# The feature interaction of a recommender tower as two 64-row halves of the TensorE array

## The chip, the cores and the metric

The kernel runs on one core of one Trainium2 chip. The metric is the time of one execution on the device, in microseconds; the median of three runs of the kernel before is given, and later versions are compared with it on the same chip.

## What is computed

For each of 512 rows of `ids`, 39 embedding rows of 16 float32 values are gathered (e, 512 x 39 x 16). Two compressed-interaction layers follow, then a small perceptron:

```python
z1 = einsum('bmd,bnd->bdmn', e, e)          # all pairs of fields, for each of 16 d
X1 = einsum('bdp,po->bod', z1, W0)          # 128 outputs
z2 = einsum('bmd,bnd->bdmn', e, X1)         # 39 x 128 pairs
X2 = einsum('bdp,po->bod', z2, W1)          # 128 outputs
z  = concat([X1.sum(d), X2.sum(d)])         # 256 values a row
h  = relu(concat([z, dense_ctx]) @ W_top1 + b_top1)
h  = relu(h @ W_top2 + b_top2)
y  = h @ W_top3
```

Since X2 is summed over d, the kernel forms z[b, m, n] = sum over d of e[b, m, d] * X1[b, n, d] first (the "interaction", with a column of ones as a fortieth m, which gives X1's own sum) and applies W1 to that.

## The kernel before

The batch is cut into four tiles of 128 rows. A tile has 128 x 16 = 2048 columns (a row of the batch and a d), cut into four groups of 512 columns (`q`, 16 in all). A group is four blocks (`j`) of 128 columns, and a block is 16 d times 8 batch rows (`BB`), which stand on the 128 partitions when the block is turned.

Every engine has its own program in the order in which the code issues it; semaphores join them. Around a group the work is this:

- GpSimd gathers embedding rows for a tile; ScalarE copies them three times over into `ext` (`extend_early`, `extend_late`); PE turns `ext` (`turn_tile`, L646); ScalarE and VectorE copy the result to `turned` (`take_turned`, L340); DMAs on SP's queue lay shifted rows of it out as `left` and `right`.
- VectorE multiplies `right` by `left` (`multiply`, L503 and L508), and PE's layer 1 (`layer1`, L659) contracts each product, 117 or 78 rows, with `wr` in four chunks (`i`) for each group, four matmuls for each of its one or two shifted copies; ScalarE takes the finished X1 to `x1_sb` (L380), 128 columns of a block on the partitions.
- PE turns the group's e (`turn_e`, L667: four transposes of 39 rows), and VectorE spreads it into `diag` (`spread`, L518): for block j, batch row b and field m, the value of e stands on the 16 partitions of b and zero on all others, by a product with the mask `own`. So one matmul of `x1_sb` (128 partitions, 128 columns) with `diag` (128 partitions, 8 x 40 = 320 columns) sums over d for eight batch rows apart (`interact`, L675).
- ScalarE copies that to `z_sb` (`take_z`, L387), and `layer2` (L685) applies W1 once a tile is full, in parts of six fields. `hidden1`, `hidden2`, `output` (L694, L695, L702, L709) are the perceptron.

A float32 matmul is two matmul instructions, each with a weight load of its own; this text calls such an instruction a pass. In PE's program a group's two pairs of interactions stand behind layer 1's chunks 1 and 2 of the next group, and e's turn behind chunk 3. The last group's interactions stand together, in the tail (L798), ahead of a whole `layer2`.

The outputs of L646, L667 and L675 go to a ring of three PSUM banks in the order of `turn_entries`: for a group z0, z1, z2, z3, e. An entry waits until the one three places before it has been taken, so z3 waits for ScalarE's copy of z0, and e for that of z1:

```python
    out = out + (tile[q // GROUPS + 1] if turns_first(q) else []) + (z[q - 1] if q else []) + e[q]
```

Of the kernel before, what the change touches and what calls it, by code (L numbers as in the profile page):

```python
# [12 lines left out]
P = 128  # L13
B, NF, D, O = 512, 39, 16, 128
# [10 lines left out]
GB = COLS // D  # L25
BB = P // D
SUB = GB // BB
MX = NF + 1
SELS = KT + 1
GS = TILES * GROUPS  # L30
# [11 lines left out]
TURNED = R + BACK  # L42
# [36 lines left out]
def turns_first(q):  # L79

    return q % GROUPS == GROUPS - 1 and q < GS - 1
# [5 lines left out]
def layer2_part(c):  # L87
    t, i = c // (GROUPS * CHUNKS) - 1, c % (GROUPS * CHUNKS) - (CHUNKS + 1)
    if t < 0 or t == TILES - 1 or i < 0:
        return None  # L90
    m0 = i * L2_SHARE
    return (t, m0, min(m0 + L2_SHARE, NF)) if m0 < NF else None
# [6 lines left out]
def turn_entries():  # L99
    tile = [[("tile", t, b) for b in range(4)] for t in range(TILES)]  # L100
    e = [[("e", q, 0)] for q in range(GS)]
    z = [[("z", q, j) for j in range(SUB)] for q in range(GS)]
    out = tile[0]
# [10 lines left out]
def cin_tower(nc, A, out):  # L114
    ctx = ExitStack()
    with ctx:
        def sb(name, shape, dt=F32):
            return ctx.enter_context(nc.sbuf_tensor(name, shape, dt))

        def sem(name):  # L120
            return ctx.enter_context(nc.semaphore(name))
# [12 lines left out]
        ident = sb("ident", [P, P])  # L134
        sel = sb("sel", [NF, SELS, P], BF16)
        pick = sb("pick", [NF, WIN], BF16)
        own = sb("own", [P, BB])
        shift = sb("shift", [NF, R])
        onehot = sb("onehot", [P, SELS, WIN], BF16)
        wr = sb("wr", [R, KT, O])  # L140
# [13 lines left out]
        turned = [there[0:TURNED, :, :] for there in turned_room]  # L154
# [2 lines left out]
        right_all = sb("right", [P, NR * 2, COLS])  # L157
        right = [right_all[:, 2 * p:2 * p + 2, :] for p in range(NR)]
        x1_sb = [sb(f"x1_sb{p}", [P, SUB, O]) for p in range(2)]
        diag = [sb(f"diag{p}", [P, SUB, BB, MX]) for p in range(2)]  # L160
        z_all = sb("z_sb", [P, 2, MX, TILE])
        z_sb = [z_all[:, p] for p in range(2)]
        look_first = sb("look_first", [LOOK_P, 1], I32)
# [41 lines left out]
        def turn_bank(*entry):  # L205
            return ps_turn[turn_order.index(entry) % 3]

        def x_bank(q):
            return ps_x[q % 2]
# [45 lines left out]
        s_diag = sem("s_diag")  # L255
        s_z = sem("s_z")
        s_z_sb = sem("s_z_sb")
# [79 lines left out]

        def take_turned(copy, t, b):

            return copy(turned[t % 2][:, :, :].rearrange("r g (j d b) -> r d (g j) b", d=D, b=BB)[:, b * 4:(b + 1) * 4, :, :],  # L340
                        turn_bank("tile", t, b)[0:TURNED, :].rearrange("r (d n b) -> r d n b", d=4, b=BB))

        @block.scalar
        def _(act):
# [33 lines left out]
            def take_x1(q):  # L378
                act.wait_ge(s_l1, (q + 1) * CHUNKS)
                nc.scalar.copy(x1_sb[q % 2][:, :, :],  # L380
                               x_bank(q)[:, :].rearrange("p (j o) -> p j o", j=SUB)).then_inc(s_x1, 1)

            def take_z(q, j):
                act.wait_ge(s_z, q * SUB + j + 1)
                t, g = divmod(q, GROUPS)
                b0 = g * GB + j * BB
                nc.scalar.copy(z_sb[t % 2][:, :, b0:b0 + BB].rearrange("n m b -> n b m"),  # L387
                               turn_bank("z", q, j)[:, 0:BB * MX].rearrange("n (b m) -> n b m", m=MX)).then_inc(s_z_sb, 1)

            def take_r2(t):  # L390
                act.wait_ge(s_r2, t + 1)
# [13 lines left out]
            def take_y(t):  # L405
                act.wait_ge(s_y, t + 1)
                nc.scalar.copy(y_sb[:, t * TILE:(t + 1) * TILE], ps_mlp[0:1, 0:TILE]).then_inc(s_y_sb, 1)
# [35 lines left out]
            for q in range(GS):  # L443
                for i in range(CHUNKS):
                    c = q * CHUNKS + i
# [24 lines left out]
            take_y(TILES - 2)  # L470
            for j in range(SUB):
                take_z(GS - 1, j)
# [12 lines left out]
        def _(dve):  # L485
# [26 lines left out]
            def spread(q, j):  # L512
                if j == 0:
                    dve.wait_ge(s_m, q + 1)
                if q >= 2:
                    dve.wait_ge(s_z, (q - 2) * SUB + j + 1)
                e_m = turn_bank("e", q, 0)[:, j * NF:(j + 1) * NF].unsqueeze(1)
                nc.vector.tensor_tensor(diag[q % 2][:, j, :, 0:NF], e_m.to_broadcast([P, BB, NF]),  # L518
                                        own[:, :].unsqueeze(2).to_broadcast([P, BB, NF]),
                                        ALU.mult).then_inc(s_diag, 1)  # L520

            def add_ctx(t):
# [28 lines left out]
            def take_look(t):  # L551
                dve.wait_ge(s_look, t + 1)
                for n, f in enumerate(look):
# [6 lines left out]
            dve.wait_ge(s_look_first, 1)  # L560
            nc.vector.tensor_copy(look_first_f[:, :], look_first[:, :]).then_inc(s_ids_f, 1)
            dve.wait_ge(s_ident, 16)
            nc.vector.tensor_reduce(own[:, :], ident[:, :].rearrange("p (d c) -> p c d", c=BB), mybir.AxisListType.X,
                                    ALU.add).then_inc(s_own, 1)
            dve.wait_ge(s_own, 1)
            for p in range(2):
                nc.vector.tensor_copy(diag[p][:, :, :, NF:MX],
                                      own[:, :].unsqueeze(1).unsqueeze(3).to_broadcast([P, SUB, BB, 1]),
                                      ).then_inc(s_ones, 1)
            dve.wait_ge(s_ps_onehot, 1)  # L570
            nc.vector.tensor_copy(onehot[:, :, :], ps_onehot[:, 0:SELS * WIN].rearrange("p (k f) -> p k f", f=WIN),
# [36 lines left out]
            for q in range(GS):  # L608
                for i in range(CHUNKS):
                    c = q * CHUNKS + i  # L610
# [12 lines left out]
            for j in range(SUB):  # L623
                spread(GS - 1, j)

        @block.tensor
        def _(pe):
            def take_turn(*entry):
                e = turn_order.index(entry)
                if e >= 3:  # L630
                    kind, n, j = turn_order[e - 3]
                    if kind == "tile":
                        pe.wait_ge(s_turned_d if j % 2 else s_turned_a, 2 * n + j // 2 + 1)
                    elif kind == "e":
                        pe.wait_ge(s_diag, (n + 1) * SUB)
                    else:
                        pe.wait_ge(s_z_sb, n * SUB + j + 1)
                return turn_bank(*entry)
# [29 lines left out]
                                               ident[0:NF, 0:NF])  # L668
                last.then_inc(s_m, 1)

            def interact(q, j):
                if j == 0:
                    pe.wait_ge(s_x1, q + 1)
                pe.wait_ge(s_diag, q * SUB + j + 1)
                nc.tensor.matmul(take_turn("z", q, j)[:, 0:BB * MX], x1_sb[q % 2][:, j, :],  # L675
                                 diag[q % 2][:, j, :, :].rearrange("p b m -> p (b m)"),
                                 start=True, stop=True).then_inc(s_z, 1)

            def layer2(t, m0, m1):
                if m0 == 0:  # L680
# [52 lines left out]
            for k in range(SELS):  # L733
                last = nc.tensor.matmul(ps_onehot[:, k * WIN:(k + 1) * WIN], sel[:, k, :], pick[:, :],
                                        start=True, stop=True)
# [4 lines left out]
            for m in range(M1):  # L740
                nc.tensor.matmul(bank[m][:, :], wt1_ctx[:, m * P:(m + 1) * P], ctx_t[:, :],  # L741
                                 start=True, stop=True).then_inc(s_ctx, 1)
# [5 lines left out]
            for e in range(2 * KT):  # L748
                k2 = e // 2
                r = P if k2 < KT - 1 else REM  # L750
                pe.wait_ge(s_place, e + 1)
                for k in range(KT):
                    last = nc.tensor.matmul(ps_place[k // 2][:, k % 2].rearrange("r h o -> r (h o)"),  # L753
                                            place[e % 3][0:r, k * R:(k + 1) * R],
                                            w0_parts[0:r, k2, :, :].rearrange("p h o -> p (h o)"),
                                            start=(e == 0 and k % 2 == 0),
                                            stop=(e == 2 * KT - 1 and (k % 2 == 1 or k == KT - 1)))
# [12 lines left out]
            for q in range(GS):  # L770
                for i in range(CHUNKS):
                    c = q * CHUNKS + i
                    layer1(c)
                    if i == 0 and turns_first(q):
                        turn_tile(q // GROUPS + 1)
                    if q == 1 and i == 0:
                        look_up(1)
                    if q > 0 and 1 <= i < 3:
                        interact(q - 1, 2 * i - 2)
                        interact(q - 1, 2 * i - 1)  # L780
                    if i == 3:
                        turn_e(q)
                    part = layer2_part(c)
                    if part:
                        layer2(*part)
                    if i == 1 and mlp_tile(q) is not None:
                        hidden1(mlp_tile(q))
                    if i == 3 and mlp_tile(q) is not None:
                        hidden2(mlp_tile(q))
                    if i == 1 and q > 0 and mlp_tile(q - 1) is not None:  # L790
                        output(mlp_tile(q - 1))
            t = TILES - 1
# [1 line left out]
            for m in range(M1 - 1):  # L794
                nc.tensor.matmul(ps_last1[m], wt1_ctx[:, w1_part[m]], ctx_t[:, t * TILE:B], start=True, stop=False)
            output(TILES - 2)
            for j in range(SUB):
                interact(GS - 1, j)  # L798
            nc.tensor.matmul(ps_last1[M1 - 1], wt1_ctx[:, w1_part[M1 - 1]], ctx_t[:, t * TILE:B], start=True, stop=False)
            layer2(t, 0, NF)  # L800
            for m in range(M1):
# [4 lines left out]
            for m in range(M2):  # L806
                for c in range(M1):
                    if m == 0:
                        pe.wait_ge(s_h1_sb, TILES - 1 + c + 1)
                    last = nc.tensor.matmul(ps_last2[m][:, 0:TILE], wt2[:, c, m * P:(m + 1) * P], h1_sb[:, c, :],  # L810
                                            start=(c == 0), stop=(c == M1 - 1))
                last.then_inc(s_h2, 1)
            for c in range(M2):
                pe.wait_ge(s_h2_sb, TILES - 1 + c + 1)
                last = nc.tensor.matmul(ps_last_y[0:1, 0:TILE], wt3[:, c:c + 1], h2_sb[:, c, :],
                                        start=(c == 0), stop=(c == M2 - 1))
# [120 lines left out]
```

## Time and profile before

| | |
|---|---|
| median of 3 runs | 272.35 us (271.48 to 272.65) |
| profiled execution | 273.25 us, of which the span is 271.2 us |
| PE matmul busy | 247.2 us, 91% of the span |
| PE weight loads busy | 221.2 us, 82% |
| VectorE busy | 135.9 us, 50% |
| ScalarE busy | 95.2 us, 35% |
| GpSimd busy | 135.9 us, 50% |
| interaction matmuls (L675) | 128 passes, 40.3 us |
| mean granted clock of PE | 0.937 |

Times in rows count from the span's start. Matmuls are pipelined, so their rows overlap: what a pass costs is read from the distance between the starts of groups of passes, not from the duration of a row. Weight loads (PEld) overlap matmuls (PE). A wait is put down to the last semaphore that came.

### The profile page before, as it was taken

Reading aid. Unit: us, or ns where it says so; the run is one execution under the profiler, and the core shown is the slowest. Engines: PE = TensorE matmul, PEld = TensorE weight load, DVE = VectorE, ACT = ScalarE, POOL = GpSimd, SP = SyncE. Lnnn points to the kernel's source line nnn. Section 1 sums busy time; section 2 is a strip of 40 time slices with the busy share of each in tenths; the row PEclk is TensorE's granted clock in tenths of the full one; section 3 lists DMA queues with packets and bytes.
Section 4 is the critical chain, followed back from the end, with each engine's and each line's share of the span. In section 5 each row is a group of like instructions: output and inputs, shape, how many; then the busy total and the mean of one; then the engine's idle time right before and its main releaser. Section 6 shows DMA issues by size and latency. Waiting matters only on the chain.

```text
span 271.2 us, 4680 instructions
## 1 busy us (share of the span) xinstructions
PE 247.2 (91%) x1912; PEld 221.2 (82%) x1912; DVE 135.9 (50%) x208; ACT 95.2 (35%) x164; POOL 135.9 (50%) x143
## 2 busy tenths in 40 slices
PE   4559893789998989999999999999999999999997
PEld 4426882479997978999989899998988999999695
DVE  1757896349785356845144854613285717043000
ACT  2337033101347254331636333137163422223403
POOL 4777777778777777777777777740000000000000
PEclk9965896558999999999999999999999999999999
DMA  4595000277773177773016767500377760000000
GB/s 139 125 370 184 7 6 9 50 221 224 206 213 85 43 235 226 224 217 93 9 29 206 208 208 225 160 7 0 97 225 233 227 213 2 0 2 0 0 2 0
DMA packets 22524, 33.43 MB, mean 123 GB/s; under 512 B 5344, under 2 KB 8805, under 8 KB 22376
## 3 DMA queue, kind: packets, MB, share of 16 engines
q1 hardware_dynamic: 18088, 32.01, 37.3%
q0 software_dynamic: 4416, 1.14, 4.3%
q8 instruction: 15, 0.25, 0.4%
q14 instruction: 5, 0.04, 0.0%
HBM read 6.53 MB, written 0.00 MB: 24 GB/s over the span
## 4 chain that ended last, share of the span: by engine, by line
PE 71%; POOL 11%; DMA 6%; ACT 5%; issue 4%; SPq 1%; DVE 1%
PE bank L659 34%; PE bank L685 13%; POOL emb L333 11%; PE bank L675 11%; PE bank L646 4%; PE bank L702 2%; DMA left<-turned 2%; ACT ext L349 2%; PE bank L667 2%; ACT z_sb L387 2%; DMA right<-turned 2%; DMA emb<-in_tbl,ids 1%; SPq L298 1%; DMA ids<-in_ids 1%; DVE turned L340 1%
## 5 line engine op out<-in xcount | busy, mean ns | idle before, releaser
L333 POOL DMA_INDIRECT emb<-in_tbl,ids x138 | 135.5, 982 | 43.9 <-issue 41.8
L659 PE MATMUL bank<-wr,right 117*128 117x128 f32 x768 | 96.2, 280 | 1.3 <-DVE right L508 1.3
L659 PEld LDWEIGHTS bank<-wr,right 117*128 117x128 f32 x768 | 93.0, 196 | 4.1 <-DVE right L508 1.9
L508 DVE TENSOR_TENSOR right<-right,bank 117x1024 f32<-117x1024 f32 x48 | 58.0, 1215 | 21.9 <-DMA right<-turned 21.9
L387 ACT COPY z_sb<-bank 128x320 f32<-128x320 f32 x64 | 39.9, 722 | 58.2 <-PE bank L675 58.2
L518 DVE TENSOR_TENSOR diag<-bank,own 128x312 f32<-128x312 f32 x64 | 26.4, 474 | 50.2 <-PE bank L667 50.2
L675 PE MATMUL bank<-diag,x_sb 128*128 128x320 f32 x128 | 40.3, 436 | 1.3 <-ACT z_sb L387 1.3
L685 PEld LDWEIGHTS bank<-z_sb,w 128*128 128x128 f32 x312 | 37.5, 192 | 2.7 <-ACT z_sb L387 0.6
L685 PE MATMUL bank<-z_sb,w 128*128 128x128 f32 x312 | 39.1, 277 | 0.4 <-ACT z_sb L387 0.4
L675 PEld LDWEIGHTS bank<-diag,x_sb 128*128 128x128 f32 x128 | 21.5, 190 | 7.8 <-issue 3.1
L376 ACT COPY bank<-left 117x512 f32<-117x512 f32 x15 | 8.9, 592 | 41.2 <-DMA left<-turned 41.2
L349 ACT COPY ext<-emb 128x1536 f32<-128x1536 f32 (+1 forms) x8 | 14.3, 1800 | 14.8 <-DMA emb<-in_tbl,ids 14.8
L659 PE MATMUL bank<-wr,prod 78*128 78x128 f32 x128 | 18.6, 291 | 0.9 <-DVE prod L503 0.9
L503 DVE TENSOR_TENSOR prod<-turned,bank 78x512 f32<-78x512 f32 x16 | 10.9, 679 | 15.7 <-ACT bank L376 13.4
L659 PEld LDWEIGHTS bank<-wr,prod 78*128 78x128 f32 x128 | 16.3, 200 | 2.8 <-issue 2.5
L646 PE MATMUL bank<-ident,ext 128*123 128x128 f32 x64 | 9.9, 318 | 6.7 <-ACT ext L364 6.7
L753 PE MATMUL bank<-w_parts,place 128*117 128x256 f32 (+1 forms) x98 | 14.5, 303 | 1.1 <-DVE place L536 0.9
L380 ACT COPY x_sb<-bank 128x512 f32<-128x512 f32 x16 | 9.3, 584 | 17.3 <-PE bank L659 15.3
L646 PEld LDWEIGHTS bank<-ident,ext 128*123 128x123 f32 x64 | 9.1, 221 | 7.3 <-issue 7.3
L753 PEld LDWEIGHTS bank<-w_parts,place 128*117 128x117 f32 (+1 forms) x98 | 13.1, 193 | 2.4 <-DVE place L536 1.1
L536 DVE TENSOR_TENSOR place<-onehot,bank 128x819 fp32r<-128x819 bf16 (+1 forms) x14 | 13.5, 999 | 2.5 <-PE bank L753 2.5
L741 PE MATMUL bank<-ctx_t,wt_ctx 16*128 16x512 f32 x8 | 7.2, 1076 | 4.8 <-DMA b<-in_b 4.8
(70 smaller groups left out, 142.1 us busy)
## 6 DMA issues: line engine op xcount, KB each, us to landing
right<-turned SPq DMA_DIRECT2D x96, 234.0 KB
left<-turned SPq DMA_DIRECT2D x45, 78.0 KB
w<-in_w SPq DMA_DIRECT2D x1, 2496.0 KB, 9.3
emb<-in_tbl,ids POOLq DMA_INDIRECT x138, 2.4
wt<-in_wt SPq DMA_DIRECT2D x2, 512.0 KB
z_sb<-in_tbl SPq DMA_DIRECT2D x9, 62.5 KB
right<-in_w SPq DMA_DIRECT2D x1, 448.0 KB, 3.0
right<-in_w_mirror SPq DMA_DIRECT2D x1, 448.0 KB, 5.5
```

Source lines behind the costliest of these rows:

```text
L333: nc.gpsimd.indirect_dma_start(out=emb[:, t % NE, f * D:(f + 1) * D], out_offset=None, in_=A[f"tbl_{f}"], in_offset=bass.IndirectOffsetOnA ...
L349: nc.scalar.copy(thrice[:, :, :, f0:f1], fields[:, :, f0:f1].unsqueeze(1).to_broadcast([P, 3, D, f1 - f0]),).then_inc(s_ext, 1)
L387: nc.scalar.copy(z_sb[t % 2][:, :, b0:b0 + BB].rearrange("n m b -> n b m"), turn_bank("z", q, j)[:, 0:BB * MX].rearrange("n (b m) -> n b m ...
L503: nc.vector.tensor_tensor(prod0[q % 2][:, :], turned[t % 2][0:ROWS0, g, :], ps_left[q % 2][0:ROWS0, :], ALU.mult).then_inc(s_prod, 1)
L508: nc.vector.tensor_tensor(right[rc % NR][0:R], right[rc % NR][0:R], ps_left[q % 2][0:R, :].unsqueeze(1).to_broadcast([R, 2, COLS]), ALU.mu ...
L518: nc.vector.tensor_tensor(diag[q % 2][:, j, :, 0:NF], e_m.to_broadcast([P, BB, NF]), own[:, :].unsqueeze(2).to_broadcast([P, BB, NF]), ALU ...
L536: last = nc.vector.tensor_tensor(to.rearrange("p (k i m) -> p k i m", k=STEP, i=3), windows(onehot[0:r, a, :], BACK, (0, STEP), (STEP, 3), ...
L646: last = nc.tensor.transpose(ps[0:TURNED, d * TILE:(d + 1) * TILE], ext[:, b * 4 + d, :], ident[:, :])
L659: last = nc.tensor.matmul(x[:, j * O:(j + 1) * O], prod[:, j * P:(j + 1) * P], wr[0:r, k, :], start=(k == 0 and j == 0), stop=(k == KT - 1 ...
L675: nc.tensor.matmul(take_turn("z", q, j)[:, 0:BB * MX], x1_sb[q % 2][:, j, :], diag[q % 2][:, j, :, :].rearrange("p b m -> p (b m)"), start ...
L685: last = nc.tensor.matmul(ps_mlp[:, 0:TILE], w1[:, field(m), :], z_sb[t % 2][:, m, :], start=(m == 0), stop=(m == NF - 1))
L753: last = nc.tensor.matmul(ps_place[k // 2][:, k % 2].rearrange("r h o -> r (h o)"), place[e % 3][0:r, k * R:(k + 1) * R], w0_parts[0:r, k2 ...
```

## The change

The interaction of a block is done in two halves. Rows 0 to 63 of the partitions hold 16 d of four batch rows, rows 64 to 127 those of the other four. Each half is a matmul of its own over 64 rows with a `diag` of 4 x 40 = 160 columns, and the two write different banks. A pair of blocks (j, j+1) is now one call: the upper halves of both go to one bank, the lower halves of both to the other, so the number of banks, of copies by ScalarE and of their elements stays (4 of 320 a group). `own` and `diag` shrink to four batch rows, `spread` writes 156 columns in place of 312, and `take_turned` and `take_z` order the columns accordingly.

```diff
+HALVES = 2
+HB = BB // HALVES
+HP = P // HALVES
...
-        diag = [sb(f"diag{p}", [P, SUB, BB, MX]) for p in range(2)]
+        diag = [sb(f"diag{p}", [P, SUB, HB, MX]) for p in range(2)]
...
-            return copy(turned[t % 2][:, :, :].rearrange("r g (j d b) -> r d (g j) b", d=D, b=BB)[:, b * 4:(b + 1) * 4, :, :],
-                        turn_bank("tile", t, b)[0:TURNED, :].rearrange("r (d n b) -> r d n b", d=4, b=BB))
+            return copy(turned[t % 2][:, :, :].rearrange("r g (j d b) -> r d (g j) b", d=D, b=HB)[:, b * 4:(b + 1) * 4, :, :],
+                        turn_bank("tile", t, b)[0:TURNED, :].rearrange("r (d n b) -> r d n b", d=4, b=HB))
...
-                b0 = g * GB + j * BB
-                nc.scalar.copy(z_sb[t % 2][:, :, b0:b0 + BB].rearrange("n m b -> n b m"),
-                               turn_bank("z", q, j)[:, 0:BB * MX].rearrange("n (b m) -> n b m", m=MX)).then_inc(s_z_sb, 1)
+                n, h = divmod(j, HALVES)
+                b0 = g * GB + n * 2 * BB
+                nc.scalar.copy(z_sb[t % 2][:, :, b0:b0 + 2 * BB].rearrange("n m (i h b) -> n h i b m", i=2, h=HALVES)[:, h],
+                               turn_bank("z", q, j)[:, 0:BB * MX].rearrange("n (i b m) -> n i b m", i=2, m=MX)).then_inc(s_z_sb, 1)
...
-                    dve.wait_ge(s_z, (q - 2) * SUB + j + 1)
+                    dve.wait_ge(s_z, (q - 2) * SUB + j // 2 * 2 + 2)
...
-                nc.vector.tensor_tensor(diag[q % 2][:, j, :, 0:NF], e_m.to_broadcast([P, BB, NF]),
-                                        own[:, :].unsqueeze(2).to_broadcast([P, BB, NF]),
+                nc.vector.tensor_tensor(diag[q % 2][:, j, :, 0:NF], e_m.to_broadcast([P, HB, NF]),
+                                        own[:, :].unsqueeze(2).to_broadcast([P, HB, NF]),
...
-            def interact(q, j):
-                if j == 0:
+            def interact(q, n):
+
+                if n == 0:
                     pe.wait_ge(s_x1, q + 1)
-                pe.wait_ge(s_diag, q * SUB + j + 1)
-                nc.tensor.matmul(take_turn("z", q, j)[:, 0:BB * MX], x1_sb[q % 2][:, j, :],
-                                 diag[q % 2][:, j, :, :].rearrange("p b m -> p (b m)"),
-                                 start=True, stop=True).then_inc(s_z, 1)
+                z = [take_turn("z", q, 2 * n + h) for h in range(HALVES)]
+                for i in range(2):
+                    j = 2 * n + i
+                    pe.wait_ge(s_diag, q * SUB + j + 1)
+                    for h in range(HALVES):
+                        rows = slice(h * HP, (h + 1) * HP)
+                        last = nc.tensor.matmul(z[h][:, i * HB * MX:(i + 1) * HB * MX], x1_sb[q % 2][rows, j, :],
+                                                diag[q % 2][rows, j, :, :].rearrange("p b m -> p (b m)"), start=True, stop=True)
+                        if i == 1:
+                            last.then_inc(s_z, 1)
...
-                        interact(q - 1, 2 * i - 2)
-                        interact(q - 1, 2 * i - 1)
+                        interact(q - 1, i - 1)
```

PE's program at the third group (q = 2), before. L659 is layer 1 (eight matmuls a chunk: `right` products), L675 the interaction, L667 the turn of e; `s_diag` is VectorE's spread, `s_z_sb` ScalarE's copy of a z bank, `s_x1` its copy of X1:

```order
L659 MATMUL bank<-wr,right 128x128 [waits s_prod]
L659 MATMUL bank<-wr,right 128x128 x7
L675 MATMUL bank<-diag,x_sb 128x320 [waits s_z_sb,s_diag,s_x1]
L675 MATMUL bank<-diag,x_sb 128x320 [waits s_z_sb,s_diag]
L659 MATMUL bank<-wr,right 128x128 [waits s_prod]
L659 MATMUL bank<-wr,right 128x128 x7
L675 MATMUL bank<-diag,x_sb 128x320 [waits s_diag]
L675 MATMUL bank<-diag,x_sb 128x320 [waits s_z_sb,s_diag]
```

The same place of the change; its lines are L666 for layer 1 and L688 for the interaction:

```order
L666 MATMUL bank<-wr,right 128x128 [waits s_prod]
L666 MATMUL bank<-wr,right 128x128 x7
L688 MATMUL bank<-diag,x_sb 128x160 [waits s_z_sb,s_diag,s_x1]
L688 MATMUL bank<-diag,x_sb 128x160
L688 MATMUL bank<-diag,x_sb 128x160 [waits s_diag]
L688 MATMUL bank<-diag,x_sb 128x160
L666 MATMUL bank<-wr,right 128x128 [waits s_prod]
L666 MATMUL bank<-wr,right 128x128 x7
L688 MATMUL bank<-diag,x_sb 128x160 [waits s_diag,s_z_sb]
L688 MATMUL bank<-diag,x_sb 128x160
L688 MATMUL bank<-diag,x_sb 128x160 [waits s_diag]
L688 MATMUL bank<-diag,x_sb 128x160
```

Two matmuls of 320 columns became four of 160 at each place, and the wait for a z copy (`s_z_sb`), which in the second pair stood at its last matmul, now stands at its first. Everything else on PE keeps its place.

## Rows read from the trace of the kernel before

**Rows 1.** The page: busy time and share, and PE's granted clock in 40 slices.
```profile
PE 247.2 (91%) x1912; PEld 221.2 (82%) x1912; DVE 135.9 (50%) x208; ACT 95.2 (35%) x164; POOL 135.9 (50%) x143
...
PEclk9965896558999999999999999999999999999999
```
**Rows 2.** The page: the chain that ended last, by engine and by line.
```profile
PE 71%; POOL 11%; DMA 6%; ACT 5%; issue 4%; SPq 1%; DVE 1%
PE bank L659 34%; PE bank L685 13%; POOL emb L333 11%; PE bank L675 11%; PE bank L646 4%; PE bank L702 2%; DMA left<-turned 2%; ACT ext L349 2%; PE bank L667 2%; ACT z_sb L387 2%; DMA right<-turned 2%; DMA emb<-in_tbl,ids 1%; SPq L298 1%; DMA ids<-in_ids 1%; DVE turned L340 1%
```
**Rows 3.** Groups by form: count | busy us, mean ns | idle before.
```profile
L675 PE MATMUL bank<-diag,x_sb 128*128 128x320 f32 x128 | 40.3, 436 | 1.3 <-ACT z_sb L387 1.3
...
L518 DVE TENSOR_TENSOR diag<-bank,own 128x312 f32<-128x312 f32 x64 | 26.4, 474 | 50.2 <-PE bank L667 50.2
```
**Rows 4.** Pieces of the chain, 168 to 182 us: start, us on the chain.
```profile
171.58 1.53 PE bank L685 x12
...
175.34 1.79 PE bank L659 x16
177.13 1.08 PE bank L675 x4
```
**Rows 5.** Timeline of PE and its weight loads around e's turn: start, us.
```profile
183.59 1.95 PE L659 MATMUL bank<-wr,right 117*128 117x128 f32 x16
185.47 0.44 PE L667 MATMUL bank<-ident,turned 39*128 39x39 f32 x4
185.84 0.94 PE L685 MATMUL bank<-z_sb,w 128*128 128x128 f32 x6
186.61 1.06 PE L659 MATMUL bank<-wr,prod 78*128 78x128 f32 x8
...
185.47 0.32 PEld L667 LDWEIGHTS bank<-ident,turned 39*128 39x128 f32 x4
...
186.50 0.97 PEld L659 LDWEIGHTS bank<-wr,prod 78*128 78x128 f32 x8
```
**Rows 6.** L667's weight loads: ns min/median/max.
```profile
L667 PEld LDWEIGHTS bank<-ident,turned x64: 134/139/142, 65.5 to 249.0; 39*128 39x128 f32 x64
```
**Rows 7.** Timeline of the tail.
```profile
249.17 2.05 PE L702 MATMUL bank<-h_sb,wt 128*128 128x128 f32 x16
...
251.15 0.93 PE L795 MATMUL bank<-ctx_t,wt_ctx 16*128 16x128 f32 x6
...
252.01 0.60 PE L709 MATMUL bank<-h_sb,wt 128*1 128x128 f32 x4
...
252.54 2.47 PE L675 MATMUL bank<-diag,x_sb 128*128 128x320 f32 x8
...
253.38 2.35 ACT L387 COPY z_sb<-bank 128x320 f32<-128x320 f32 x4 [0.48 <-PE bank L675]
...
255.78 2.39 PE L685 MATMUL bank<-z_sb,w 128*128 128x128 f32 x19 [0.37 <-ACT z_sb L387]
```
**Rows 8.** Weight loads from 251.0 us: to 251.3, and to 251.2.
```profile
251.15 0.29 PEld L795 LDWEIGHTS bank<-ctx_t,wt_ctx 16*128 16x128 f32 x2
...
251.15 0.18 PEld L795 LDWEIGHTS bank<-ctx_t,wt_ctx 16*128 16x128 f32 x1
```
**Rows 9.** Timeline at two waits of a group's fourth interaction.
```profile
105.54 0.30 PEld L675 LDWEIGHTS bank<-diag,x_sb 128*128 128x128 f32 x2 [0.35 <-issue]
...
197.38 0.30 PEld L675 LDWEIGHTS bank<-diag,x_sb 128*128 128x128 f32 x2 [0.73 <-issue]
...
198.02 1.95 PE L659 MATMUL bank<-wr,right 117*128 117x128 f32 x16
```
**Rows 10.** Timeline ahead of the second tile's turn.
```profile
83.28 1.28 ACT L387 COPY z_sb<-bank 128x320 f32<-128x320 f32 x2 [1.59 <-PE bank L675]
...
88.22 2.05 PE L646 MATMUL bank<-ident,ext 128*123 128x128 f32 x16 [1.19 <-ACT ext L364]
```
**Rows 11.** PE's waits: us in total, times, longest.
```profile
PE bank L675 <- ACT z_sb L387: 1.3, 2, 1.0
```

More of the change, by code:

```diff
@@ L136, in cin_tower @@
         pick = sb("pick", [NF, WIN], BF16)
-        own = sb("own", [P, BB])
+        own = sb("own", [P, HB])
         shift = sb("shift", [NF, R])
@@ L562, in _ @@
             dve.wait_ge(s_ident, 16)
-            nc.vector.tensor_reduce(own[:, :], ident[:, :].rearrange("p (d c) -> p c d", c=BB), mybir.AxisListType.X,
+            nc.vector.tensor_reduce(own[:, :], ident[:, :].rearrange("p (d c) -> p c d", c=HB), mybir.AxisListType.X,
                                     ALU.add).then_inc(s_own, 1)
@@ L567, in _ @@
                 nc.vector.tensor_copy(diag[p][:, :, :, NF:MX],
-                                      own[:, :].unsqueeze(1).unsqueeze(3).to_broadcast([P, SUB, BB, 1]),
+                                      own[:, :].unsqueeze(1).unsqueeze(3).to_broadcast([P, SUB, HB, 1]),
                                       ).then_inc(s_ones, 1)
@@ L796, in _ @@
             output(TILES - 2)
-            for j in range(SUB):
-                interact(GS - 1, j)
+            for n in range(SUB // 2):
+                interact(GS - 1, n)
             nc.tensor.matmul(ps_last1[M1 - 1], wt1_ctx[:, w1_part[M1 - 1]], ctx_t[:, t * TILE:B], start=True, stop=False)
```

## The prediction

> **What bounds the kernel now.** I read the page's busy shares first, then the chain of waits, then the groups of instructions by form, then the timeline around the lines that the diff touches. TensorE (PE) is busy 91% of the span, and its granted clock stands at 9 tenths or more from the eleventh slice on (68 us) [rows 1]: 2.4 GHz, the higher of its two levels. VectorE is busy 50%. The chain that ended last runs over PE for 71% and over GpSimd, DMA and ScalarE for most of the rest, in the list of its pieces mainly before 57 us [rows 2]. So from there on, what lengthens a stretch of PE's program lengthens the kernel, and what VectorE saves is hidden under PE. The changed matmul (L675) is 64 matmuls of two passes each (x128 counts passes), 40.3 us of rows, 11% of the chain [rows 2, 3].
>
> **Prices that rows give.** A pass over 320 columns costs 0.27 us (four in 1.08), one over 128 columns 0.112 us (sixteen in 1.79) [rows 4]. Both fit a stream of 0.84 to 0.87 ns a column, so a pass of 160 columns takes 0.135 us. Before, a pair of interactions is four passes: 1.08 us. After, it is eight passes of 160 columns: also 1.08 us one after another, and less only if the passes of the two halves run side by side.
>
> The price that the change adds is the change of array shape. Layer 1 before and behind uses 117 or 78 rows; the halves use 64. The kernel already has such changes: the transposes of e (39 rows), the context matmuls (16 rows) and the output (1 column). Take e at 185.47 [rows 5]. The sixteen passes before it began at 183.59 and should have made room at 183.59 + 16 x 0.112 = 185.38; e begins at 185.47, 0.09 late. Its four weight loads of 0.14 [rows 6] are over after 0.32, so they stand 0.06 apart, and four would take 0.25; layer 2 starts 0.37 later: 0.12 more. Layer 2's six passes then take 0.77, not 0.67: 0.10. Together 0.31 us for going and coming back. Another e shows the last part in the chain: the twelve passes behind it take 1.53 us, and 12 x 0.112 is 1.34 [rows 4]. The tail says the same with full loads: L702's sixteen passes take 1.98 (251.15 less 249.17) and not 1.79, and L795's six take 0.86 (252.01 less 251.15) and not 0.67 [rows 7]; each stretch between two changes of shape pays 0.19: 0.10 because its first weight load isn't hidden, 0.09 because PE runs empty before the next shape's first load. The sign of it in a row is where weights and matmul start: 0.11 apart where the shape stays (186.50 and 186.61), together where it changes (185.47 and 185.47) [rows 5]. The Trainium skill (TensorEngine Tiling (Array Packing), Key Properties) says that changing the tiling mode, not merely the tile, drains TensorE. By that rule the trace agrees, with 0.19 us for each change.
>
> So each pair of interactions now enters and leaves the 64-row shape: 2 x 0.19 = 0.39 us, 32 times, where before it paid nothing.
>
> **What side-by-side can give back.** The passes of a pair, in program order: a, b (upper half of j), c, d (lower half of j), a', b', c', d' (the same for j+1). Two passes of one half can't overlap: the best is b with c, d with a', b' with c', since PE begins passes in order. That is five steps of 0.135 in place of eight: 0.69 us. But every pass has its own 128-column weight load, and two such loads stand 0.11 us apart even right behind a change of shape (0.29 for two of 0.18 [rows 8]). Four prices for a pair:
> - loads of the two halves at once, streams overlapped: 0.69 + 0.39 = 1.08, no gain, no loss;
> - streams overlapped, loads one at a time (0.107): the starts fall at 0, 0.136, 0.214, 0.350, 0.428, 0.564, 0.642, 0.778; 0.78 + 0.135 + 0.39 = 1.30, a loss of 0.22;
> - each load begins only with the pass before it, as all rows of before have it: last start at 0.865, 1.39, a loss of 0.31;
> - nothing overlaps: 8 x 0.135 + 0.39 = 1.47, a loss of 0.39.
> No row of before has two halves of the array at work at once, so this is the unknown. I take the second: the nearest rows have loads one at a time [rows 8], and it lies between the ends.
>
> **Where it counts.** 32 pairs. Two are the tail. Three wait for a ScalarE copy: z's bank comes from a ring of three and the fourth z of a group needs the first one's copy; before, only the last interaction waited (three times; two of them are 105.54 and 197.38), now the whole pair does. At 197.38 the next layer-1 pass came 0.64 us behind the release (198.02) [rows 9]; now 0.11 + 0.78 + 0.135 + 0.19 = 1.21: +0.57 each, 1.7 us. Two of these stand behind a turn of tiles, and the loss of the pair ahead of them vanishes in the wait, whose end ScalarE's copy of the left rows sets. One pair, that before 83.28, starts a chain over its z copies and ScalarE's long copies to `ext` to the transposes at 88.22, for which PE sat idle 1.19 us [rows 10]. Its copies began 0.74 behind the pair's start; now b' is whole after 0.09 + 0.11 + 0.56 + 0.135 + 0.20 of latency, 1.09, both copies then follow at once: +0.35 to +0.4. The other 24 pairs cost 0.22: 5.4 us.
>
> Tail: the first interaction starts at 252.54, copies follow at 253.38, layer 2 at 255.78 [rows 7]. Now the first z is whole only with b' (0.11 + 0.56 + 0.135 + 0.20, 1.0), copied in 0.59, which releases the second pair at about 254.18; again 1.0, then two copies, 1.18: layer 2 at about 256.4, +0.6. Sum 5.4 + 1.7 + 0.4 + 0.6 = 8.1 us on the profiled 273.25, that is 281.4; against the median of the runs (272.35, 0.9 lower) **280.5 us**, 3% slower.
>
> **At no cost.** The spread on VectorE: 64 instructions of 312 columns, 474 ns each [rows 3], become 156 columns, perhaps 0.27 us. 13 us less, but hidden by PE's own work: PE's waits for an interaction name ScalarE's z copies and no spread [rows 11]. Without that cover each spread would gain 0.2, which I exclude for that row. The z copies (320 elements) and the turned copies (512) keep their sizes; their inner runs go from 8 to 4 values. My bounds for that are nothing and 0.1 us a turned copy, of which four lie in the path at each of four turns; half of them hide behind each other, so under 1 us. I take nothing, the likelier end for a copy whose long strides stay. What ScalarE has queued behind a z copy (h1, the next `ext`) comes later by the same tenths; where that reaches PE it is counted above.
>
> **Rivals.**
> 1. The loads of both halves run together. 24 pairs cost nothing; the three waits cost 0.34 each, the chain 0.2, the tail 0.3: +1.5, **273.9 us**, 0.6% slower. For it: distinct rows of the array. Against: nothing in the trace. The Trainium skill (TensorE: Matmul & The Clock Gate, Part 3) tells of matmuls in different row groups starting about 4 ns apart, and of loads pulled ahead for a row group that isn't in use. By that rule it would be this rival.
> 2. Little or no overlap (0.31 to 0.39 a pair): +10.6 to +13.2, **283 to 285.6**. For it: every load in the trace starts with the pass before. Against: the halves write banks of their own and share no operand, so nothing in the code ties one to the other.
> 3. Short loads: weights of 64-row tiles load as fast as e's transposes (0.06 apart). Then a pair costs 0.69 + 0.31 = 1.00, -0.08 x 24 = -1.9, plus 1.1 at waits and tail: **271.5**, no change. Against: L795's loads, 16 rows, stand 0.11 apart, not 0.06 [rows 8].
> 4. Faster: the drain is not paid around these pairs (hidden behind the other half, or not asked for by this shape), with full overlap. A pair falls to 0.69: -0.39 x 24 = -9.4, +1.0 at waits and tail: **264**. It decides if going and coming back costs under about 0.33 us a pair and loads run together. Against: e's transposes and the stretches of the tail paid it [rows 5, 7].
>
> **How the numbers follow.** Forecast 0.38, rival 1 0.23, rival 2 0.17, rival 3 0.11, rival 4 0.11. A measurement here can tell about 0.5% (1.4 us) from no change. Rival 1 lies on that edge (a quarter of it within), rival 3 mostly within, a fifth of it faster: faster 0.13, same 0.14, slower 0.73. The range drops rival 4, a part of 3 and the worst of 2: 272.0 to 285.5.
>
> **What would show it.** In the new profile: the weight load of a pair's first pass starts with its matmul, not 0.11 ahead (switch paid); the time from a pair's first pass to layer 1 or 2 behind it: 1.1 us (full load), 0.9 (rival 1), 1.3 (no overlap); PE's idle before the second pair at the three places; VectorE's busy time down 10 us or more with no effect. I'd be wrong if a pair takes clearly under 1.08 in all, or if the chain leaves PE.

## The result

The change ran in 270.87 us (median of 20 runs, 268.79 to 273.81), the kernel before in 271.99 us (20 runs, 270.80 to 274.98): a ratio of 0.9944, 95% interval 0.9919 to 0.9969. A second series on another chip gave 0.9924 (0.9886 to 0.9961). It is 0.6 to 0.8% faster. (Ratios here and below compare means over undisturbed runs alone, so they can differ by some tenths of a per cent from the quotient of the medians.) The forecast was 280.5 us and 3% slower; the sign was wrong, and the time lies below the range.

The page of the changed kernel (profiled execution 271.43 us, span 269.6), beside [rows 1, 3]. First busy time, granted clock in 40 slices, then groups by form:

```profile
PE 243.0 (90%) x2040; PEld 220.5 (82%) x2040; DVE 125.9 (47%) x208; ACT 96.1 (36%) x164; POOL 135.5 (50%) x143
...
PEclk9955995759999979999999999999999999999799
...
L525 DVE TENSOR_TENSOR diag<-bank,own 128x156 f32<-128x156 f32 x64 | 16.0, 311 | 48.2 <-PE bank L674 48.1
L688 PE MATMUL bank<-diag,x_sb 64*128 64x160 f32 x256 | 26.1, 322 | 2.9 <-issue 2.9
```

The interaction's rows fell from 40.3 to 26.1 us. VectorE lost 10 us. The granted clock shows two slices of 7 tenths that the kernel before hasn't: the 15th (94 to 101 us) and the 38th (249 to 256 us).

How a pair looks now. The chain behind the last turn of tiles (start, us on the chain): sixteen passes of layer 1, the pair, then two passes of the perceptron (L708), the first work in the full shape again:

```profile
188.51 1.79 PE bank L666 x16
190.29 0.74 PE bank L688 x8
191.04 0.42 PE bank L708 x2
191.46 0.22 PE bank L709 x2
```

and the timeline from 190.15 to 190.24 (start, us, form, count of passes begun up to 190.24): layer 1's last two passes, then the first weight loads and matmuls of the pair:

```profile
189.91 0.39 PE L666 MATMUL bank<-wr,right 117*128 117x128 f32 x2
...
190.22 0.19 PEld L688 LDWEIGHTS bank<-diag,x_sb 64*128 64x128 f32 x2
190.22 0.41 PE L688 MATMUL bank<-diag,x_sb 64*128 64x160 f32 x2
```

Eight passes take 0.74 us. Two matmul passes, and two weight loads, have begun within 0.02 us of each other: the halves load together and stream together, and all eight passes go in four steps of 0.135: 0.54, and with 0.11 for the first load and 0.09 ahead of the next shape 0.74. It isn't the five steps or more that I had counted. The change of shape is there as well: weights and matmul start together, at 190.22, where the two last passes ahead made room at 189.91 + 2 x 0.112 = 190.13 (0.09 late), and L708's two passes take 0.42 in place of the 0.22 that such a pair costs.

### The profile page after: what moved, and what is told of

The parts are those of the page before. It is cut to its first block, busy times and chain, and to the rows that moved or that the text cites. A ratio compares the mean times of both kernels' runs of the same rounds, so it can differ in the third digit from the quotient of the medians.

```text
span 269.6 us, 4920 instructions
## 1 busy us (share of the span) xinstructions
PE 243.0 (90%) x2040; PEld 220.5 (82%) x2040; DVE 125.9 (47%) x208; ACT 96.1 (36%) x164; POOL 135.5 (50%) x143
## 4 chain that ended last, share of the span: by engine, by line
PE 75%; POOL 11%; issue 5%; ACT 4%; DMA 3%; DVE 1%; SPq 0%
PE bank L666 38%; PE bank L699 15%; POOL emb L339 11%; PE bank L688 9%; PE bank L653 4%; PE bank L716 2%; PE bank L674 2%; ACT ext L355 2%; DMA right<-turned 2%; PE bank L708 1%; PE bank L709 1%; DMA emb<-in_tbl,ids 1%; DMA ids<-in_ids 1%; ACT z_sb L394 1%; PE bank L823 1%
## 5 line engine op out<-in xcount | busy, mean ns | idle before, releaser
L666 PE MATMUL bank<-wr,right 117*128 117x128 f32 x768 | 99.2, 285 | 2.4 <-DVE right L515 2.4
L666 PEld LDWEIGHTS bank<-wr,right 117*128 117x128 f32 x768 | 93.5, 199 | 5.4 <-DVE right L515 2.7
L394 ACT COPY z_sb<-bank 128x320 f32<-128x320 f32 x64 | 40.7, 738 | 59.7 <-PE bank L688 59.7
L699 PE MATMUL bank<-z_sb,w 128*128 128x128 f32 x312 | 42.0, 289 | 0.9 <-ACT z_sb L394 0.9
L699 PEld LDWEIGHTS bank<-z_sb,w 128*128 128x128 f32 x312 | 38.1, 199 | 3.4 <-issue 2.1
L525 DVE TENSOR_TENSOR diag<-bank,own 128x156 f32<-128x156 f32 x64 | 16.0, 311 | 48.2 <-PE bank L674 48.1
L688 PE MATMUL bank<-diag,x_sb 64*128 64x160 f32 x256 | 26.1, 322 | 2.9 <-issue 2.9
L688 PEld LDWEIGHTS bank<-diag,x_sb 64*128 64x128 f32 x256 | 18.4, 186 | 7.0 <-issue 3.6
L382 ACT COPY bank<-left 117x512 f32<-117x512 f32 x15 | 8.9, 591 | 40.3 <-DMA left<-turned 38.0
L666 PE MATMUL bank<-wr,prod 78*128 78x128 f32 x128 | 18.6, 290 | 0.9 <-DVE prod L510 0.9
L666 PEld LDWEIGHTS bank<-wr,prod 78*128 78x128 f32 x128 | 16.3, 200 | 2.1 <-issue 1.7
```

Source lines behind the costliest of these rows:

```text
L394: nc.scalar.copy(z_sb[t % 2][:, :, b0:b0 + 2 * BB].rearrange("n m (i h b) -> n h i b m", i=2, h=HALVES)[:, h], turn_bank("z", q, j)[:, 0:B ...
L666: last = nc.tensor.matmul(x[:, j * O:(j + 1) * O], prod[:, j * P:(j + 1) * P], wr[0:r, k, :], start=(k == 0 and j == 0), stop=(k == KT - 1 ...
L688: last = nc.tensor.matmul(z[h][:, i * HB * MX:(i + 1) * HB * MX], x1_sb[q % 2][rows, j, :], diag[q % 2][rows, j, :, :].rearrange("p b m -> ...
L699: last = nc.tensor.matmul(ps_mlp[:, 0:TILE], w1[:, field(m), :], z_sb[t % 2][:, m, :], start=(m == 0), stop=(m == NF - 1))
```

## The experiments

A number that serves as a ruler: from the start of layer 1's sixteen passes ahead of this pair to the perceptron's third pass. In the change it is 191.46 - 188.51 = 2.95 us.

**Another order of the four matmuls (e1).** Both matmuls of the upper half stand ahead of both of the lower half, so that no passes of different halves are neighbours except in the middle.

```diff
-                for i in range(2):
-                    j = 2 * n + i
-                    pe.wait_ge(s_diag, q * SUB + j + 1)
-                    for h in range(HALVES):
-                        rows = slice(h * HP, (h + 1) * HP)
+                pe.wait_ge(s_diag, q * SUB + 2 * n + 2)
+                for h in range(HALVES):
+                    rows = slice(h * HP, (h + 1) * HP)
+                    for i in range(2):
+                        j = 2 * n + i
```

> The change with the four matmuls of a pair in another order: upper half of j, upper half of j+1, then lower half of j, lower half of j+1. Theory N (passes of matmuls that stand next to each other in the program and lie in different halves start together): only the second and third matmul meet, six steps of 0.136 us in place of four, so 1.02 us from a pair's first pass to the next work where the change has 0.744, and 7 to 8 us more than the change in all, about 278. Theory Q (the engine picks passes of both halves freely out of its queue): 0.744 stays, about 271. The recorded idea (passes start strictly one after the other in program order): seven steps, 1.15 us, about 281.

Measured: 270.32 us, ratio 0.9925 (0.9889 to 0.9961), the same as the change. Its chain at the same pair:

```profile
188.08 1.79 PE bank L666 x16
189.87 0.75 PE bank L688 x8
190.62 0.42 PE bank L708 x2
191.03 0.22 PE bank L709 x2
```

and its timeline from 189.75 to 189.81, read as above:

```profile
189.80 0.41 PE L688 MATMUL bank<-diag,x_sb 64*128 64x160 f32 x2
```

0.75 us, and two passes have begun within 0.02 us of each other at the start of the pair. Passes of one half don't run together (e2, next), so these are of the two halves. Of these two orders neither is slower, even where the lower half's first matmul is the third of four: theory Q holds, and the recorded idea of strict order falls. Whether the matmuls are reordered by PE's queue or before they reach it, the trace doesn't tell.

**The same shape without overlap (e2).** Both halves read rows 0 to 63; the lower 64 rows are left out of the sums.

```diff
-                        rows = slice(h * HP, (h + 1) * HP)
+                        rows = slice(0, HP)
```

> The change with both halves read from rows 0 to 63, which leaves the lower rows out of the sums: the same 64-row shape, passes and columns, but nothing can run side by side. If the gain is all overlap: eight steps of 0.136 us, 1.28 us from first pass to the next work (0.744 plus 0.54), 14 to 17 us above the change, about 286. If part of the gain is that 64-row passes are cheap in themselves: nearer to 1.0, under 280.

Measured: 287.45 us, ratio 1.0575 (1.0516 to 1.0633). The chain:

```profile
197.05 1.79 PE bank L666 x16
198.84 1.28 PE bank L688 x8
200.12 0.42 PE bank L708 x2
200.53 0.22 PE bank L709 x2
```

The ruler reads 200.53 - 197.05 = 3.48. Overlap is worth 3.48 - 2.95 = 0.53 us a pair, four steps out of eight, and about 17 us of the kernel (5.75% of 272 lost where the change gained 0.6 to 0.8%), which is 32 times 0.53.

**The same passes without the change of shape (e3).** Each of the four matmuls runs over all 128 rows, and so adds the two batch halves together, which the reference does not.

```diff
-                        rows = slice(h * HP, (h + 1) * HP)
+                        rows = slice(0, P)
```

> The change with each matmul over all 128 rows, so that both batch halves are summed together in each (a wrong sum, same operands and columns): eight passes of 160 columns, no change of shape, no overlap. 1.08 us from first pass to the next, as before. It keeps the change's other parts: the pair waits as a whole, VectorE writes half. Theory W (the wait of the whole pair is what eats the gain, also through PE's clock): idle of 1 us or more before a second pair, a stretch at the lower clock behind it or in the tail, 1.5 to 4 us slower than before. Rival H (the lower clock comes with half-height passes): no new stretch at the lower clock, at most 1.5 us slower.

Measured: 274.31 us, ratio 1.0091 (1.0056 to 1.0126). The chain:

```profile
191.94 1.79 PE bank L666 x16
193.73 1.09 PE bank L688 x8
194.82 0.22 PE bank L708 x2
195.04 0.22 PE bank L709 x2
```

The ruler reads 3.10, and 3.48 with the shape changed and nothing else different: going and coming back costs 0.38 us a pair. The recorded sum had 0.39. The kernel is 2.5 us slower than before although it has the shorter spread: what VectorE saves buys nothing, and the wait of whole pairs costs. Its PE waits 2.3 us at pairs in all, before it was 1.3. Its time lies where theory W had it, but no stretch at the lower clock came behind the waits, as rival H had said.

**The wait alone (e7).** The kernel before, where a pair's first interaction also waits for the second one's bank.

```diff
+                        take_turn("z", q - 1, 2 * i - 1)
                         interact(q - 1, 2 * i - 2)
...
+                if j % 2 == 0:
+                    take_turn("z", GS - 1, j + 1)
                 interact(GS - 1, j)
```

> The kernel before with one thing of the change: a pair's first interaction also waits until the bank of its second one is free. Theory W: 1.5 to 4 us slower than before, PE idle by over 1 us in front of a pair behind the turn of a tile and in the tail, and there a stretch at the lower clock. Rival H: 1 to 1.5 us slower (waits alone), clock as before.

Measured: 273.09 us, ratio 1.0054 (1.0026 to 1.0082), 1.5 us (0.7 to 2.2). PE's waits (us in total, times, longest), beside [rows 11]:

```profile
PE bank L675 <- ACT z_sb L387: 2.2, 3, 1.5
```

The waits are real. But the profile shows no stretch at the lower clock behind 68 us: cost and clock are as rival H had them, and theory W is wrong on the clock in this kernel.

**The first fix: copies ahead of the left rows (e4, e5, e6).** ScalarE takes z0 and z1 first (e4; e5 is that order in the kernel before); e6 also puts the four context matmuls between the tail's two pairs.

```diff
-                    if i == 1 and q < GS - 1:
-                        take_left(q + 1)
-                    if q > 0 and 1 <= i < 3:
-                        take_z(q - 1, 2 * i - 2)
-                        take_z(q - 1, 2 * i - 1)
+                    if q > 0 and i == 1:
+                        take_z(q - 1, 0)
+                        take_z(q - 1, 1)
+                    if i == 1 and q < GS - 1:
+                        take_left(q + 1)
+                    if q > 0 and i == 2:
+                        take_z(q - 1, 2)
+                        take_z(q - 1, 3)
```

> The change itself once more, beside the next three on the same chip: 0.5% faster than before, clock lowered for a stretch behind a waiting pair or in the tail in most executions.

> The change, with ScalarE copying z0 and z1 of a group ahead of the left rows of the next one, not behind. Theory W: the second pairs behind the turns of tiles and at 105 us no longer wait (1.7 us of idle at 94 gone), the lower clock behind them too; 1.5 to 3 us faster than the change, about 268.5. Rival: the left copy comes later and VectorE's products with it, no gain or a loss. Rival H: waits gone but the clock as in the change, under 1 us.

> The kernel before with the same order on ScalarE. Its waits there were 1.3 us in all (one of them in the tail), so 0 to 1 us faster than before. With the one above it gives what the halves are worth without the waits: 3 to 4 us by 26 pairs at 0.142 us.

> As e4, and in the tail the four context matmuls stand between the two pairs of the last group, where PE otherwise waits 1.1 us for the copy of z0. Theory W: another 1 us from the filled gap, up to 1.7 us more if the lower clock of the tail goes: about 266.5. Rival: the tail is bound by ScalarE's four copies, and PE's order there gives under 0.5 us.

| kernel | median us | ratio to before | interval |
|---|---|---|---|
| the change again (a0) | 270.44 | 0.9924 | 0.9886 to 0.9961 |
| e4 | 270.00 | 0.9877 | 0.9815 to 0.9939 |
| e5 (before, same order) | 271.87 | 0.9982 | 0.9948 to 1.0015 |
| e6 | 270.96 | 0.9898 | 0.9840 to 0.9956 |

In e4 the wait at the turn of tiles is gone from the pair and stands a little later, at layer 1's first chunk with `right` products. Timeline of e4 (idle before, and what ended it, in brackets):

```profile
92.05 0.81 PE L691 MATMUL bank<-diag,x_sb 64*128 64x160 f32 x8
...
97.45 2.05 PE L669 MATMUL bank<-wr,right 117*128 117x128 f32 x16 [1.15 <-DVE right L518]
```

and the change at the same pair:

```profile
94.84 0.81 PE L688 MATMUL bank<-diag,x_sb 64*128 64x160 f32 x8 [1.67 <-issue]
95.58 3.49 PE L666 MATMUL bank<-wr,right 117*128 117x128 f32 x16
```

VectorE's product there waited for its DMA, so the next bound behind the first turn of tiles is the arrival of data. The interval of e4 overlaps the change's: 0.4 us gained by the medians, 1.3 by the ratios, not clear of noise, and not 1.5 to 3. Between e4 and e5, which have the same order of copies, lie 1.05%, 2.9 us, near the 3 to 4 that were expected for the halves without the waits. e6 gains nothing that can be measured. In its profile layer 2 of the tail starts no sooner behind the first pair, which starts at 248.84:

```profile
249.59 1.15 PE L813 MATMUL bank<-ctx_t,wt_ctx 16*128 16x128 f32 x8
...
252.80 3.57 PE L702 MATMUL bank<-z_sb,w 128*128 128x128 f32 x16 [1.31 <-ACT z_sb L394]
```

Layer 2 starts there 3.96 us behind the pair, where the change has 252.53 - 248.80 = 3.73: the eight context passes, with changes of shape of their own, take 1.08 us where the gap was 0.82, and ScalarE's last two copies still stand ahead of layer 2. That PE's order gives under 0.5 us there is what the rival had said; that ScalarE's copies alone bind the tail isn't shown.

**The second fix: e's turn beside the pair (e9, e10, e11).** The transposes of e use 39 rows, and the idea is that they count as the same shape as 64. In e9 they stand straight behind the second pair; e10 adds e4's order; e11 makes the same move in the kernel before.

```diff
-                    if i == 3:
+                    if i == 2:
                         turn_e(q)
```

> The change, with the turn of e (39 rows, also a 64-row shape) issued straight behind the second pair of interactions, not behind the next chunk of layer 1. If a change of shape is what costs and two neighbours of one shape share it, each group saves one going and one coming: e's 0.31 us, 15 times, 4 to 5 us less than the change, about 266. Rival: a transpose and a matmul don't share the shape, or the drain belongs to the semaphore waits: within 0.5 us of the change.

> The last one with ScalarE's copies of z0 and z1 ahead of the left rows. By the profile of the version with that order alone the wait behind the first turn of tiles only moves to VectorE's right products, so 0 to 1 us less than the last one, about 265.5.

> The kernel before with the turn of e at the same new place, behind the second pair of interactions, which there run over 128 rows. If the gain of the version with halves and e side by side (2.9% under before) comes from the shared shape, this one has none: e still pays 0.31 us, within 0.5% of before. If it comes from e being turned earlier, this one gains about 2% as well.

| kernel | median us | ratio to before | interval |
|---|---|---|---|
| e9 | 265.09 | 0.9707 | 0.9662 to 0.9752 |
| e10 | 265.90 | 0.9734 | 0.9685 to 0.9783 |
| e11 | 272.06 | 1.0003 | 0.9980 to 1.0025 |

Timeline of e9 at one such place, matmuls and then their weight loads:

```profile
80.18 0.81 PE L688 MATMUL bank<-diag,x_sb 64*128 64x160 f32 x8
80.83 0.38 PE L674 MATMUL bank<-ident,turned 39*128 39x39 f32 x4
81.14 1.05 PE L666 MATMUL bank<-wr,right 117*128 117x128 f32 x7
...
80.18 0.57 PEld L688 LDWEIGHTS bank<-diag,x_sb 64*128 64x128 f32 x8
80.69 0.40 PEld L674 LDWEIGHTS bank<-ident,turned 39*128 39x128 f32 x4
```

e's first load (80.69) runs under the pair's last passes, 0.14 ahead of its matmul (80.83): no drain between them. e's own two changes of shape, 0.31 us by [rows 5], are gone 15 times: 4.6 us. Measured are 2.2 to 2.4% against the change, 5.9 to 6.4 us; where the rest comes from isn't shown. The shape is the cause, not the earlier turn by itself, since e11 gains nothing. e9 beats both kernels; e10's copies ahead of the left rows add nothing to it that can be measured (0 to 1 us was expected).

**Half the work, full shape (e8).** The matmul of each block runs over 128 rows into 160 columns; the other half of each z is left as it lay.

```diff
-                    for h in range(HALVES):
-                        rows = slice(h * HP, (h + 1) * HP)
-                        last = nc.tensor.matmul(z[h][:, i * HB * MX:(i + 1) * HB * MX], x1_sb[q % 2][rows, j, :],
-                                                diag[q % 2][rows, j, :, :].rearrange("p b m -> p (b m)"), start=True, stop=True)
-                        if i == 1:
-                            last.then_inc(s_z, 1)
+                    nc.tensor.matmul(z[i][:, 0:HB * MX], x1_sb[q % 2][:, j, :],
+                                     diag[q % 2][:, j, :, :].rearrange("p b m -> p (b m)"), start=True, stop=True).then_inc(s_z, 1)
```

> The full-row kernel with half of its interaction left out: each block's matmul over 128 rows writes 160 columns (four passes a pair), the other half of each z is left as it lay. No change of shape, and PE waits and idles at least as long as in the change. It asks about the lower clock and the switch's price. 0.54 us from a pair's first pass to the next against 0.744 + 0.20 in the change: about 7 to 9 us under the change. Theory S (the lower clock comes with 64-row passes): PE's time at the lower clock stays as in the kernel before, about 31 us an execution (1 less the mean granted clock, times two, times the span). Theory I (it comes with PE idle in front of waiting pairs): 34 us or more.

Measured: 265.05 us, ratio 0.9665 (0.9592 to 0.9737), from three runs (a fourth took 1083 us and is left out): 2.6% of 272, 7 us, under the change, as expected. By the pair alone it would be more: 0.54 in place of 0.94 is 0.40, over 24 pairs 9.6 us. But e8's PE waits longer than the change's, 4.9 us in place of 2.9 at pairs and 8.4 in place of 6.4 for `ext`. So the 7 us are no full price of the change of shape; that price is the 0.38 of e2 and e3.

**The lower clock.** From every execution's mean granted clock and span one can work out PE's time at the lower level (1.2 GHz), as 2 x (1 - clock) x span. Medians over the runs compared:

| kernel | runs | us at 1.2 GHz | the kernel before in that series | half-height passes | PE's wait at pairs, us (profile) |
|---|---|---|---|---|---|
| e7 | 11 | 30.5 | 30.8 | no | 2.2 |
| e3 | 9 | 30.6 | 30.8 | no | 2.3 |
| e5 | 10 | 30.7 | 30.8 | no | 1.0 |
| e11 | 12 | 27.5 | 30.7 | no | 1.3 |
| the change, both series | 19 and 10 | 33.9 and 34.1 | second: 30.8 | yes | 2.9 and 3.8 |
| e1 | 10 | 34.3 | 30.8 | yes | 2.4 |
| e2 | 5 | 37.7 | 30.8 | yes | 1.5 |
| e4 | 4 | 32.5 | 30.8 | yes | 1.2 |
| e6 | 4 | 35.9 | 30.8 | yes | under 0.5 |
| e9 | 6 | 34.3 | 27.5 | yes | 2.7 |
| e10 | 6 | 34.3 | 27.5 | yes | 0.8 |
| e8 | 3 | 34.2 | 27.5 | no | 4.9 |

The kernel before itself reads 27.5 to 30.8, with 1.3 us of waits at pairs; most of its time at the lower level lies before 68 us [rows 1], where the clock differs from one execution to the next.

In the change's profile the stretches at the lower clock behind 68 us are these (PE busy, weight loads, ..., granted clock 0.72 of 94 to 100 us, and 0.51 of 252.9 to 256.4):

```profile
94.00:100.00 6.00, 5.16 (x32) 4.75 (x33) 2.92 (x3) 3.14 (x6) 4.53 (x5) 0.72 0.73 219
...
252.90:256.40 3.50, 3.50 (x20) 3.50 (x19) 0.00 (x0) 0.00 (x0) 0.00 (x0) 0.51 0.00 0
```

The second stands in layer 2 of the tail, right behind the two pairs between which PE had waited 0.82 us (and then 0.87 for the copies). The row's twenty passes, those at its edges included, would need 2.2 us at 0.112 and took 3.5. The same stretch of the tail can be read off the ends: from layer 2's start to the end of the span, it is 271.2 - 255.78 = 15.42 us before [rows 7] and 269.6 - 252.53 = 17.07 in the change, 1.65 more for the same work. A typical execution has 3 us more at the lower clock, which at half pace is 1.5 us: an estimate, from the two series of the change.

What brings these stretches is open. Granted clock in 40 slices, of e2, e3 and e4 in this order:

```profile
PEclk9966985579997999999999999999999999999999
PEclk9955995559999999999999999999999999999999
PEclk9965996759999999999999999999999999999999
```

e2 and e3 differ in nothing but the rows that their matmuls use. e2, with 64, has a slice of 7 tenths (the 13th, 85 to 92 us) and 37.7 us at the lower level; e3, with 128, has none behind its ninth slice and 30.6 us, although its PE waits longer at pairs. So the half-height passes play a part. They aren't needed: e8 has none, and all three of its executions have 34 us, as theory I had it. And the same waits don't always bring a stretch: in the profiled execution of e4 PE waits 0.82 and 0.87 us at the same two places of the tail, no slice behind the ninth is under 9 tenths, and from layer 2's start to the end it takes 265.0 - 249.60 = 15.4 us, as before. More than that these runs don't settle.

## Why the prediction was wrong

- **The bound.** Right. PE sets the time; 10 us less on VectorE bought nothing (e3, which has the short spread and the whole pair's wait, is no faster than e7, which has the wait alone).
- **The price of a change of shape, 0.39 us a pair.** Right: 0.38 by e3 against e2. The Trainium skill (TensorEngine Tiling (Array Packing), Key Properties) says that changing the tiling mode drains TensorE; the trace agrees, with those 0.38 us for going and coming back.
- **"That is five steps", "since PE begins passes in order", and loads one at a time.** This is the step that failed. Every pass of one half had a partner in the other: four steps, in both orders of the matmuls (e1), with weight loads at most 0.02 us apart. A pair costs 0.74 where the sum had 0.11 + 0.78 + 0.135 + 0.09 = 1.11 for the same stretch, 0.37 too much; over the 24 pairs that is 8.9 us of the miss of 9.6 (280.5 less 270.9; 0.4 of it is that the kernel before itself ran in 271.99, not 272.35). By the ruler a pair takes 2.95 - 1.79 - 0.22 = 0.94 in all, under the 1.08 that the prediction had named as the sign of being wrong. Net a pair gains 3.10 - 2.95 = 0.15 us where a loss of 0.22 was forecast. The nearest rows, on which I chose, were of loads into one and the same part of the array, and could not tell. The Trainium skill (TensorE: Matmul & The Clock Gate, Part 3) states concurrent starts about 4 ns apart; the trace agrees as far as it resolves, with both within 0.02 us. I had given that rule rival 1, but priced it with the same five steps, so its 273.9 was too high too. Rival 3 gave 271.5, nearest to the time, by loads of half the length; they kept theirs (0.19) and ran beside each other instead, so its nearness is luck.
- **The wait of the whole pair.** Right in place and kind: 1.67 us of idle at 94.84, 0.82 in the tail. By itself, with pairs of the full height, it costs 1.5 us (e7). Its size was wrong by the same step: from the release to the next layer-1 pass it was to be 1.21 in place of 0.64, three times, 1.7 us; it is 95.58 - 94.84 = 0.74, so 0.3.
- **The chain to `ext`.** +0.35 to +0.4 was forecast. Before, the second tile's turn starts 88.22 - 82.54 = 5.68 us behind the pair that starts the chain; in the change that pair starts at 80.83 and the turn at 86.61, 5.78: +0.1.
- **The tail.** Layer 2 was to start 0.6 us later, counted from the first pair's start. It did start 252.53 - 248.80 = 3.73 behind it, before 255.78 - 252.54 = 3.24: +0.5, near the forecast.
- **The clock.** Not foreseen: about 1.5 us, an estimate; the sum had no term for it.
- **Rival 4** ended on the right side for the wrong reason: the drain was paid in full.

The sum with what the runs show: 24 pairs at -0.15 make -3.6; the three waiting pairs +0.3; the chain to `ext` +0.1; the tail +0.5; the clock +1.5. That is -1.2, against -1.1 by the medians, -1.5 by the ratio and -2.1 by the ratio of the second series. It was put together afterwards, its clock term is an estimate, and the others are each read from one profile, so the fit to some tenths is no proof of them.

## What to carry to other kernels

Two matmuls of half height in different halves of the array cost here as much as one, weight loads included, in both orders of the program that were tried; but each entry to and each exit from that shape costs 0.19 us, so the gain is read per stretch between two changes, not per matmul. Gather everything of one shape into one stretch: here moving four small transposes next to the pairs was worth three times what the halves gave. A call that takes two outputs at once waits for both, so look at what frees the second one.

## What the runs showed of the hardware

- Passes of the two halves start within 0.02 us of each other even when the lower half's matmul is third in the program behind two of the upper half (e1). I had expected program order.
- A weight load of the second half doesn't queue behind the first half's: two of 0.19 us began within 0.02 us.
- The drain belongs to the change of shape: 0.38 us a pair between e2 and e3, which differ in the rows alone. Between 64-row matmuls and 39-row transposes there was none (e9), the load ran 0.14 ahead.
- Stretches at half clock came late in the span in kernels with half-height passes, and in e8, whose PE waited most at pairs. One in the change's tail made the same work 1.65 us longer.
